# Recommender forward pass on eight cores: two embedding tables gathered instead of three, additions and output products rescheduled

## The diff under test

Two tables are gathered (200 indirect DMAs, four units, 36 additions), 24 are counted. An addition is due every second round instead of 8/5 rounds a group. The hidden products of a counted table other than the last come one step later. With the additions and the last unit all inside the counted steps, the code for what was left behind them is gone.

```diff
-GATHERED = 3
+GATHERED = 2
 NS = NT - GATHERED
...
 TURN_STEP = 2
+HIDDEN_STEP = 1
...
 def unit_step(g):
-    return min(ROUND_CHUNKS * (add_round(ADDS * (g + 1) - 1) + 1), COUNTED_STEPS + ROW_BLOCKS // 2)
+    return ROUND_CHUNKS * (add_round(ADDS * (g + 1) - 1) + 1)
...
     group = GROUPS * (n // ADDS) + n % ADDS + 1
-    return (8 * (group + 1) + 4) // 5
+    return 2 * (group + 1)
...
     for t in range(NS - 1):
-        features["counted", t] = CHUNKS * (t + 2)
+        features["counted", t] = CHUNKS * (t + 2) + HIDDEN_STEP
...
             for n in range(pieces, NS * SPLITS):
                 round_piece(n)
-            copy_gathered(GATHERS - 1)
             copy_sums(NS - 1)
...
-            for n in range(pieces, NS * SPLITS - 1):
+            for n in range(pieces, NS * SPLITS):
                 take_rest(n)
-            for n in range(adds, GATHERS * ADDS):
-                add_group(n // ADDS, n % ADDS + 1)
-            take_rest(NS * SPLITS - 1)
```

## The computation

```python
def _mlp(x, w1, b1, w2, b2):
    h = jax.nn.relu(x @ w1.T + b1)
    return jax.nn.relu(h @ w2.T + b2)
dense_x = _mlp(dense_features, d_w1, d_b1, d_w2, d_b2)
pooled = jax.vmap(lambda tbl, idx: jnp.take(tbl, idx, axis=0).sum(axis=1))(emb_tables, sparse_features)
emb_x = jnp.transpose(pooled, (1, 0, 2)).reshape(B, -1)
features = jnp.concatenate([dense_x, emb_x], axis=1)
logits = _mlp(features, o_w1, o_b1, o_w2, o_b2)   # hidden 512, output 1
```

## Where the time went without the edit

| what | value |
|---|---|
| time, median of 3 runs | 718.34 us (715.41 to 726.09) |
| the profiled execution | 714.67 us, span 713.1 us on its slowest core (706.0 to 713.1) |
| busy, slowest core | PE 588.6, DVE 629.4, ACT 630.2, POOL 595.4 us |
| chain that ended last | POOL 75%, issue 12%, PE 4%, ACT 3% |
| `hidden` products of TensorE (L452) | 42.3 us idle before them, released by the feature copy (L534) |
| additions of VectorE (L639) | 26.9 us idle before the 48 of them |
| TensorE clock granted, 0 to 1 | 0.95 to 1.00 in most stretches, 0.77 from 660 to 690 us |

### Profiler output for the unedited kernel

The page is one execution under the profiler, slowest core; times in us unless marked ns, Lnnn a source line. Parts: engine busy times, 40 slices in busy tenths (PEclk is TensorE's granted clock), DMA queues, the critical chain, the costliest instruction groups (busy, mean ns, idle before and its releaser), DMA issues.

```text
span 713.1 us, 14772 instructions; the slowest of 8 cores (706.0 to 713.1 us)
## 1 busy us (share of the span) xinstructions
PE 588.6 (83%) x5730; PEld 477.3 (67%) x5730; DVE 629.4 (88%) x451; ACT 630.2 (88%) x473; POOL 595.4 (83%) x313
## 2 busy tenths in 40 slices
PE   1888988998896998988799988699888889878556
PEld 1666766767666786776676766677767668666444
DVE  8879999999997999997999999799999999699322
ACT  3899999999997999999799999699999999979530
POOL 7888888888888888888888888888888888888810
PEclk9989999999998999999899999899999999989969
DMA  6283633554543445445264354334544445524210
GB/s 166 76 237 91 193 114 119 168 168 122 160 147 92 131 153 162 141 140 154 67 184 153 120 164 142 105 117 156 163 140 141 150 135 162 162 69 150 76 46 1
DMA packets 30373, 95.12 MB, mean 133 GB/s; under 512 B 7783, under 2 KB 9665, under 8 KB 30306
## 3 DMA queue, kind: packets, MB, share of 16 engines
q1 hardware_dynamic: 18850, 82.48, 35.2%
q0 software_dynamic: 9648, 10.00, 7.6%
q10 hardware_dynamic: 1808, 1.71, 1.0%
HBM read 94.16 MB, written 0.00 MB: 132 GB/s over the span
## 4 chain that ended last, share of the span: by engine, by line
POOL 75%; issue 12%; PE 4%; ACT 3%; DMA 2%; another core or an unknown queue 2%; DVE 1%; POOLq 0%; ACTq 0%; DVEq 0%
POOL rows_in L368 75%; ACT counts L553 2%; PE acc L407 2%; DMA bag_idx_sb<-bag_idx 1%; DMA rows_in<-tables,bag_idx_sb 1%; PE hidden L452 1%; ACT planes L523 1%; PE slots L385 1%; PE acc L411 1%; DVE hot_high L598 0%; DVE planes L624 0%; DVE hot_high L678 0%; PE turned L437 0%; ACT feat_t L534 0%
## 5 line engine op out<-in xcount | busy, mean ns | idle before, releaser
L368 POOL DMA_INDIRECT rows_in<-tables,bag_idx_sb x300 | 586.8, 1956 | 81.6 <-issue 80.4
L553 ACT ACTIVATE counts<-slots 128x1568 fp32r<-128x1568 uint8 x368 | 523.3, 1520 | 52.5 <-PE slots L385 28.0
L407 PE MATMUL acc<-counts,planes 128*128 128x256 f32 x1932 | 307.2, 301 | 0.7 <-DVE planes L624 0.7
L385 PE MATMUL slots<-hot_low,hot_high 115*128 115x98 bf16 x2944 | 204.4, 212 | 76.0 <-DVE hot_low L617 36.8
L385 PEld LDWEIGHTS slots<-hot_low,hot_high 115*128 115x128 bf16 x2944 | 157.0, 100 | 151.7 <-issue 134.2
L407 PEld LDWEIGHTS acc<-counts,planes 128*128 128x128 f32 x1932 | 256.2, 195 | 3.1 <-issue 3.1
L598 DVE TENSOR_TENSOR hot_high<-iota,high 114x4096 bf16<-114x4096 uint16 x92 | 210.2, 2284 | 0.0
L598 DVE TENSOR_TENSOR hot_low<-iota,low 114x3136 bf16<-114x3136 uint16 x92 | 164.4, 1786 | 4.1 <-PE slots L385 3.3
L624 DVE TENSOR_TENSOR planes<-raw,planes 128x1792 fp32r<-128x1792 f32 x69 | 139.8, 2026 | 26.5 <-ACT planes L523 20.4
L523 ACT ACTIVATE planes<-raw 128x1792 fp32r<-128x1792 f32 x69 | 119.2, 1727 | 6.6 <-PE acc L407 5.5
L617 DVE TENSOR_SCALAR hot_low<-hot_low 50x3136 bf16<-50x3136 bf16 x92 | 90.2, 980 | 9.8
(11 more groups left out here) (32 smaller groups left out, 41.2 us busy)
## 6 DMA issues: line engine op xcount, KB each, us to landing
raw<-tables SPq DMA_DIRECT2D x69, 896.0 KB
raw<-tables SPq DMA_DIRECT2D x23, 448.0 KB
w<-ow_counted SPq DMA_DIRECT2D x23, 256.0 KB
rows_in<-tables,bag_idx_sb POOLq DMA_INDIRECT x300
idx<-pair_idx SPq DMA_DIRECT2D x12, 114.0 KB
raw<-dw_t ACTq DMA_DIRECT2D x1, 1024.0 KB, 9.6
w<-ow_gathered SPq DMA_DIRECT2D x6, 128.0 KB
w<-dense_t ACTq DMA_DIRECT2D x1, 512.0 KB, 6.1
```

The lines of the kernel that those rows point to most:

```text
L368: pool.indirect_dma_start(rows_in[:, m % GROUP_RING, j * D:(j + 1) * D], None, all_rows, bass.IndirectOffsetOnAxis(ap=bag_idx[:, n:n + 1], ...
L385: last = pe.matmul(slots[:, step % SLOTS, i * STRIDE:i * STRIDE + LOW], hot_high[0:K1, r % HOTS, pair // 2, :, pair % 2], hot_low[0:K1, r ...
L407: mm = pe.matmul(acc[:, 0:NB], planes[:, split % RING, first + r, :, :].rearrange("p s d -> p (s d)").bitcast(F32R), counted_row(t, a, r). ...
L553: act.activation(stored(t, k).bitcast(F32R).rearrange("p a r (i s) -> p a r i s", s=2), src, ACT.Copy) \
```

## Timing with the edit

New time over old: 0.9689, so faster.

| | before | after |
|---|---|---|
| time, median | 718.56 us (715.41 to 726.09) | 696.64 us (696.56 to 696.76) |
| ratio | | 0.9689, 95% interval 0.9621 to 0.9756 |
| profiled execution, its span | 714.67 us, 713.1 us | 696.69 us, 695.1 us |
| spans of the cores | 706.0 to 713.1 us | 692.5 to 695.1 us |
| TensorE clock granted, mean of a core | 0.961 to 0.975 | 0.992 to 0.995 |

The kernel became 3.1% faster. The prediction had 705 us and 698 to 713; the time lies 1.4 us under that range.

The account below looks back on a forecast made before the run. Nearly full VectorE and ScalarE pace the kernel, GpSimd's gathers every fourth table and the end. Table 0 at 70.5, 22 tables of 27.6 us, end 26.8: span 704.5; plus 1.6, less one microsecond: 705 us, range 698 to 713.

Parts of the forecast that it names:

- the four long tables: Once in four tables, a table of 32.6 us, paced by GpSimd's gathers while VectorE waits; some 5 us each, 19 us together.
- both waits: VectorE's waits for gathers in the middle, 19 us, and before the last addition at the end, 8.0 us; both go.
- the extra table: One more table counted instead of gathered, claimed to add 27.6 us.
- strongest objection: Long tables come from something other than the additions: the 19 us stay, the extra table is paid, about 724 us.
- 10.5 forecast: Cut at the end, after the copy of the last table but one: 37.3 us less 10.5, leaving 26.8.
- the 2.5 us in it for the last unit's products on TensorE: At the end, the last unit's products on TensorE go away, estimated to save 2.5 us beside the 8.0 us wait.
- the start of the sum: The feature copy of table 0, put at 70.5 us, from which the forecast counted its further tables.
- 22 tables of 27.6 us: After the copy of table 0 at 70.5, 22 further tables of 27.6 us each, reaching 677.7 us.
- one microsecond for fewer additions and later products: A third of the additions gone and TensorE spared a wait for the copy: one microsecond for both, 706 to 705.
- The eight quiet tables: Tables between gathers, paced by the counted pipeline: five read at 27.9 us each and three at 27.5.
- The later products: Later hidden products spare TensorE a wait for the copy; ScalarE hardly waits for that, so they share one microsecond.

## Review

### Why the prediction was right in its mechanism and too high by 8 us

**The main cause.** VectorE adds gathered groups inside the program that also feeds TensorE, and it stood still when a group had not landed. On core 3 that was 33.1 us in 14 waits before, and none after. With two tables gathered but an addition due every 8/5 rounds the kernel took 719.63 us, as long as the kernel before, with 25.6 us of waits on its slowest core; the spacing of two rounds alone takes it to 696.64. The arithmetic shows in the rows: a table takes 27.3 us and has four rounds, so a group of five gathers came due every 1.6 x 6.8 = 10.9 us and now every 13.7, while GpSimd needs 5 x (2.14 + 0.27) = 12.0 us for one (mean of a gather after, and the gap to the next). Two gathered tables at the old pace gain nothing: on core 0 the extra counted table cost 26.9 us, and the end gave back 11.7 (37.3 to 25.6) and the start and the tables ahead of it 6.8, so that this core's span came out 8.5 us longer than in the kernel before. Whether three tables could be gathered at two rounds a group was not tried; 60 groups would need 120 rounds and there are 92.

**What the forecast had right.** That GpSimd's gathers, not the full engines, set the four long tables (32.5 to 32.9 us each on core 5) and the end; that both waits go; that the extra table costs less than they gave. Its strongest objection, that the long tables come from something else and 724 us result, fell: on core 3 no table after takes over 27.8 us. The end shrank by 11.5 us (37.3 to 25.8) against 10.5 forecast; the 2.5 us in it for the last unit's products on TensorE were not measured by themselves. The end was read on core 0, and the start of the sum on core 5 (table 0 copied at 70.5; on core 0 at 73.6). On cores 5 and 7, the slowest two, it was not the last additions that came late: there ScalarE stood still, as the last section shows.

**The step that failed: 22 tables of 27.6 us, with one microsecond for fewer additions and later products.** The forecast put 22 tables of that length between the copy of table 0 and the end. They take 27.3 us: 600.9 us in place of 607.2, so 6.3 us of the miss. The rest is the copy of table 0 at 68.4 instead of 70.5 (2.1 us) and the end (1.0 us); together 9.4 us, from the forecast span of 704.5 to 695.1, and the microsecond counted for the rest makes that the 8.4 between 705 and 696.64. I had taken the length of a table from the kernel before, with its 2.5 groups a table, as if the additions were nearly free beside full engines. (The eight quiet tables that I had read took 27.8 us on average, not 27.6; with 27.8 the miss would have been some 3.5 us larger.) They are not free: with 32 of 36 additions cut from 0.484 to 0.159 us, which leaves the sums of the gathered tables unformed, the kernel took 692.55 us, 4.1 us less, and tables with two additions and no gathered sum to turn took 26.9 us in place of 27.3. The change leaves 36 additions of 54 and two groups a table, and its additions end at 559.6 us, so that the last three of the 22 tables have no addition and no sum to turn. Those took 26.9 us, which is 2.1 us of the 6.3; the other 19 took 27.4 and make the remaining 4.2. How much of these 4.2 us comes from fewer additions was not isolated. Fewer sums to turn may have a part (a table with one took 27.7 to 27.8 us after), and short waits of 0.5 and 0.7 us before additions stood in the quiet tables of the kernel before too.

**The 2.1 us at the start** go with the same kind of wait: on core 3 of the kernel before, VectorE stood 3.26 us for gathers ahead of the second addition, which was due one round earlier than now (first line); after, that addition starts without a wait (second line).

```profile
49.32 0.49 DVE L639 TENSOR_TENSOR bag_part<-bag_part,rows_in 128x320 f32<-128x320 f32 x1 [3.26 <-DMA rows_in<-tables,bag_idx_sb]
```

```profile
54.01 0.48 DVE L639 TENSOR_TENSOR bag_part<-bag_part,rows_in 128x320 f32<-128x320 f32 x1
```

**The later products** are worth next to nothing, which the forecast said and which I then doubted: taken back alone, 697.26 us against 696.64; put alone into the kernel before, 717.87 against 718.17. The 42.3 us of TensorE's idle time before them were among the largest waits of the page before, on an engine that had time to spare.

**What a busy share tells.** The engine that set the pace before was not the busiest: GpSimd 83%, TensorE 83%, VectorE and ScalarE 88% each. The Trainium skill, "Perfetto Trace Analysis", section "Identifying the Most-Contended Engine", takes the engine with the highest occupancy as the one to optimize first. Here that points to VectorE and ScalarE. On VectorE the loss could be seen, as idle time before one short addition, but its cause was GpSimd's gathers, which the chain of waits named (POOL 75%) and no share did. After the change, with that wait gone, the two engines with the highest shares (93% and 94%) do set the length of a table: from 590 to 660 us, where no additions come, ScalarE is busy 70.00 of 70 us and a table takes 26.9, and VectorE's additions lengthen it to 27.3.

### What to carry to other kernels

When a busy engine takes in work from a slower producer at fixed places of its program, compare the two rates in the same unit (here 10.9 us due against 12.0 us needed for a group): a due rate a tenth too fast costs whole waits, and they stall everything behind that engine. Space the pick-ups by the producer's time under load, and give it only as much work as fits at that pace. And a short operation on an engine that is 93% busy is not free, even where another engine is fuller: here 10.4 us less of additions made the kernel 4.1 us shorter.

### What the runs showed of the hardware

**A gather takes longer while VectorE works.** GpSimd's gathers on core 5 of the kernel before, beside VectorE's wait from 216.3 to 221.5 us (start, duration; those at 218.62 and 219.83, left out, took 0.94 us too):

```profile
212.07 2.32 POOL L368 DMA_INDIRECT rows_in<-tables,bag_idx_sb  x1 [0.27 <-issue]
214.66 2.48 POOL L368 DMA_INDIRECT rows_in<-tables,bag_idx_sb  x1 [0.27 <-issue]
217.41 0.94 POOL L368 DMA_INDIRECT rows_in<-tables,bag_idx_sb  x1 [0.27 <-issue]
...
221.04 0.94 POOL L368 DMA_INDIRECT rows_in<-tables,bag_idx_sb  x1 [0.27 <-issue]
```

A gather takes 0.94 us while VectorE stands, and 2.3 to 2.5 us in these rows while it works. So the two hold each other up: the groups that VectorE waits for come later because it is busy, and each wait lets GpSimd catch up. With fewer waits a gather's mean rose, from 1.96 us to 2.14. On core 3 after, gathers end at a few fixed distances behind VectorE's instructions: that at 453.41 lasted until 455.73, 0.13 us after a TENSOR_SCALAR (454.63 + 0.97 = 455.60). Of the 161 gathers from 100 to 550 us, 57 end 0.1 us behind a TENSOR_SCALAR and 46 end 0.8 us behind a TENSOR_TENSOR. The Trainium skill, "SBUF — State Buffer", section "Who interferes with whom", says that VectorE and GpSimd contend only for the pair of ports that they share, and that this pair is an exclusive lock. The rows agree with a lock: most gathers end in step with VectorE's instructions and are not slowed evenly.

**TensorE's clock fell behind each long wait.** Core 5 before, stretches around the wait that ended at 221.5 us (from:to, width, busy us of PE, PEld, DVE, ACT, POOL, then the granted clock, DMA share, GB/s):

```profile
216.00:222.00 6.00, 4.48 (x50) 4.00 (x50) 0.84 (x3) 6.00 (x6) 4.91 (x5) 1.00 0.57 175
222.00:228.00 6.00, 1.80 (x21) 1.62 (x21) 5.86 (x6) 2.64 (x2) 5.20 (x3) 0.68 0.07 12
228.00:232.00 4.00, 4.00 (x36) 3.86 (x33) 4.00 (x3) 2.71 (x2) 3.61 (x2) 0.62 0.44 109
232.00:238.00 6.00, 5.75 (x63) 4.79 (x60) 5.86 (x5) 5.88 (x5) 5.04 (x4) 1.00 0.31 112
```

TensorE stood idle behind VectorE's wait and then had 0.68 and 0.62 of its clock for ten microseconds, a mixture of its two levels, 2.4 and 1.2 GHz. Behind the core's three later waits of over 5 us, the last of which ended at 623.3, like stretches show 0.50 to 0.86. The table was 4.9 us longer than a quiet one of 27.7, and VectorE's wait 5.16 us, so no further loss from the clock shows.

**ScalarE stood still at the end of some cores of the kernel before,** for reasons that stay open. Core 5:

```profile
676.59 1.48 ACT L553 ACTIVATE counts<-slots 128x1568 fp32r<-128x1568 uint8 x1 [7.71 <-remote]
683.33 1.48 ACT L553 ACTIVATE counts<-slots 128x1568 fp32r<-128x1568 uint8 x1 [5.26 <-remote]
```

Nothing that the profile shows held it ("remote" is another core or an unknown queue); GpSimd was issuing its last gathers back to back until 680.2 us. Core 7 shows the like, cores 0 to 4 and 6 do not. On cores 5 and 7 this, and not a late addition, made the end late: their last additions followed one another with 0.17 us between them. From the copy of the last table but two to the end of the span core 5 took 68.7 us and core 0, without the stand-still, 64.7. After the change no gather runs so late and there is no such wait. The runs also agree better, within 0.2 us, where before they spread over 6 us and more. That spread is not shown to come from the stand-still: with two tables gathered and additions due every 8/5 rounds the gathers end before 480 us, and the fast runs still lie between 716.07 and 721.76 us.
